# A graph network's node and last stages: three buffer slots, three lags, and stores moved to ScalarE's queue

**Profile.** The page is one execution under the profiler, slowest core; times in us unless marked ns, Lnnn a source line. Parts: engine busy times, 40 slices in busy tenths (PEclk is TensorE's granted clock), DMA queues, the critical chain, the costliest instruction groups (busy, mean ns, idle before and its releaser), DMA issues.

```text
span 5143.3 us, 34802 instructions
## 1 busy us (share of the span) xinstructions
PE 1616.2 (31%) x8230; PEld 1356.3 (26%) x8230; DVE 2746.3 (53%) x5257; ACT 997.8 (19%) x1421; POOL 3069.9 (60%) x2679
## 2 busy tenths in 40 slices
PE   0116342242554413322504256587000145200000
PEld 0015331232444412322404145587000033200000
DVE  7771167572125675014656601576887355677265
ACT  0003210011222201211201023354023022233000
POOL 2777677777752257776787777321057776077422
PEclk9999996685775655555958678776555566555555
DMA  3131211003555511122110056553145611000233
GB/s 133 25 129 34 78 33 26 21 16 113 217 216 196 193 47 29 38 58 53 30 25 17 15 177 223 214 205 133 69 148 174 191 23 21 0 14 16 75 122 116
DMA packets 176243, 471.12 MB, mean 92 GB/s; under 512 B 57174, under 2 KB 73695, under 8 KB 176112
## 3 DMA queue, kind: packets, MB, share of 16 engines
q1 hardware_dynamic: 72752, 296.79, 16.8%
q0 software_dynamic: 83200, 81.09, 7.5%
q10 hardware_dynamic: 20160, 91.76, 4.3%
HBM read 257.09 MB, written 220.92 MB: 93 GB/s over the span
## 4 chain that ended last, share of the span: by engine, by line
POOL 44%; DVE 20%; issue 16%; PE 9%; DMA 6%; ACT 4%; DVEq 1%; SPq 0%; ACTq 0%; POOLq 0%
POOL arena L645 25%; POOL corr_dram L674 13%; PE ps L1022 6%; DVE arena L1317 6%; POOL agg_dram L690 5%; DVE pool_b L1317 3%; DVE pool_a L1317 3%; DVE scratch L1326 2%; DMA agg_dram<-arena 2%; DVE small L1326 2%; PE ps L1145 2%; DMA pool_a<-in_x 1%; DMA pool_b<-in_x 1%; POOL small L700 1%; DVE arena L1663 1%
## 5 line engine op out<-in xcount | busy, mean ns | idle before, releaser
L674 POOL DMA_INDIRECT corr_dram<-arena,out_i x800 | 874.2, 1093 | 260.3 <-issue 260.3
L1317 DVE TENSOR_TENSOR arena<-arena 128x40 f32<-128x40 f32 (+5 forms) x551 | 328.5, 615 | 1181.9 <-ACT arena L718 1085.4
L718 ACT ACTIVATE tr<-ps 128x256 f32<-128x256 f32 (+1 forms) x760 | 383.2, 511 | 1461.8 <-PE ps L1059 853.8
L700 POOL TENSOR_TENSOR small<-small,power 128x20 f32<-128x20 f32 x60 | 211.6, 3526 | 746.7 <-DVEq L1311 746.7
L645 POOL DMA_INDIRECT arena<-pair_dram,pair_i x400 | 458.5, 1146 | 162.4 <-issue 127.4
L645 POOL DMA_INDIRECT arena<-point_dram,src_i x200 | 235.8, 1179 | 264.5 <-DMA point_dram<-pool_b 203.9
L690 POOL DMA_INDIRECT agg_dram<-arena,out_i x200 | 242.4, 1212 | 228.0 <-DVEq L1311 164.7
L1317 DVE TENSOR_TENSOR pool_b<-pool_b 128x128 f32<-128x128 f32 (+1 forms) x1275 | 316.6, 290 | 22.2
L645 POOL DMA_INDIRECT arena<-in_x,dst_i x200 | 203.8, 1019 | 151.1 <-DVEq L1311 90.5
L1022 PE MATMUL ps<-base_w,tr 128*128 128x256 f32 x800 | 232.3, 437 | 105.9 <-ACT tr L718 105.9
L645 POOL DMA_INDIRECT arena<-point_dram,dst_i x200 | 224.5, 1122 | 60.9 <-issue 60.9
(11 more groups left out here) (291 smaller groups left out, 4845.4 us busy)
## 6 DMA issues: line engine op xcount, KB each, us to landing
arena<-corr_dram SPq DMA_DIRECT2D x80, 640.0 KB, 5.6
corr_dram<-pool_a SPq DMA_DIRECT2D x40, 640.0 KB, 8.1
u_dram<-arena ACTq DMA_DIRECT2D x40, 640.0 KB, 6.7
r_dram<-arena ACTq DMA_DIRECT2D x40, 640.0 KB, 8.7
pair_dram<-arena SPq DMA_DIRECT2D x20, 820.0 KB, 3.4
corr_dram<-arena,out_i POOLq DMA_INDIRECT x800
xc_dram<-arena ACTq DMA_DIRECT2D x20, 640.0 KB, 9.9
pool_a<-u_dram SPq DMA_DIRECT2D x20, 640.0 KB, 5.2
```

The costliest lines, as they stand in the source:

```text
L674: gp.indirect_dma_start(corr_dram[d], bass.IndirectOffsetOnAxis(ap=out_i[d][0:P, t:t + 1], axis=0), G[d][:, t, 0:D], None, bounds_check=li ...
L700: GP.tensor_tensor(small[0:P, 4 + s, :], small[0:P, 2 + s, :], power[0:P, 1:2].broadcast_to([P, CN]), ALU.pow).then_inc(ph["rstd"], 1)
L718: return A.activation(dst, src, ACT.Copy)
L1317: link(V.tensor_tensor(o, x, y, op), w)
```

**Timings so far.**

- time, median of 3: 5137.35 us (5134.63 to 5138.42)
- profiled execution: 5145.06 us, span 5143.3 us
- PE / PEld busy: 1616.2 us (31%) / 1356.3 us (26%)
- DVE busy: 2746.3 us (53%)
- ACT busy: 997.8 us (19%)
- POOL busy: 3069.9 us (60%)
- chain that ended last: POOL 44%, DVE 20%, issue 16%, PE 9%, DMA 6%, ACT 4%
- DMA: 471.12 MB, mean 92 GB/s

**Task.**

```python
def _gnn_layer(l, h):                       # L0, two layers
    feats = [_gat(h, gat_W[l, r], ..., rels[r]) for r in range(4)]
    comb = concatenate([h] + feats, axis=1)
    z = tanh(comb @ mlp_W1[l] + mlp_b1[l]) @ mlp_W2[l] + mlp_b2[l]
    z = z + h
    return (z - mean(z)) / sqrt(var(z) + EPS) * ln_g[l] + ln_b[l]
...
# L1: hyperbolic layer, here what follows the aggregation
x = expmap(agg, x)                          # agg: sum over a node's edges
t = logmap0(x)
t = (t - mean(t)) / sqrt(var(t) + 1e-05) * ln_g + ln_b
x = expmap0(t)
x = expmap0(relu(logmap0(x)))
...
x = _layernorm(x + L0(x, edges, edge_weight))
x = _layernorm(x + L1(x, edge_weight1, edges, ...))
```

**Patch.** In layer 0's node stage the three loaded tiles have three slots instead of two, so a load waits for the chunk three before it; layer 1 keeps two. In the path without edges the stores to `rv_dram` and `agg_dram` are issued by ScalarE, and SyncE only loads. In the last stage the rows have four slots, the other loaded tile and the output tile three; VectorE takes chunk c's sum and centring, then chunk c-2's product with the root, then chunk c-1's variance; the output is stored from ScalarE's queue; the first three loads of `x0_dram` no longer wait for the scatters. The loops concerned are unrolled, except `no_edges` and `scaled` on VectorE.

```diff
-        NODE = runs(sems("node", ("tr", "trc", "mm", "u", "th", "z", "sq", "red", "var", "rstd", "h", "y"), ("uin", "rin")), L,
...
+                         var=NCHUNK, rstd=NCHUNK, h=NCHUNK))
+        s_node_u = [sem(f"s_node_u{k}") for k in range(3)]
+        s_node_r = [sem(f"s_node_r{k}") for k in range(3)]
+        RING = (3, 2)
...
-        FIN = sems("fin", ("w", "sq", "var", "rstd", "rows"), ("load", "store"))
+        FIN = sems("fin", ("w", "sq", "var", "rstd", "rows"))
+        s_fin_load = [sem(f"s_fin_load{k}") for k in range(3)]
+        s_fin_store = [sem(f"s_fin_store{k}") for k in range(3)]
...
-        n_us = [[pool_slots[0][0], area(10 * CN * D, CN, D)], [pool_slots[0][0], pool_slots[1][1]]]
-        n_z = [pool_slots[0][1], pool_slots[1][0]]
-        n_f = [area(SPARE + s * CN * D, CN, D) for s in range(2)]
+        n_us = [[pool_slots[0][0], area(10 * CN * D, CN, D), area(11 * CN * D, CN, D)], [pool_slots[0][0], pool_slots[1][1]]]
+        n_z = [pool_slots[0][1], pool_slots[1][0], area(13 * CN * D, CN, D)]
+        n_f = [area(SPARE + s * CN * D, CN, D) for s in range(2)] + [area(14 * CN * D, CN, D)]
...
-        f_x, f_5, f_q, f_o = ([area((2 * k + s) * CN * D, CN, D) for s in range(2)] for k in range(4))
+        f_x = [unit(scratch[0:P, k * CN * D:(k + 1) * CN * D]) for k in range(3)] + [area(0, CN, D)]
+        f_5 = [area((1 + k) * CN * D, CN, D) for k in range(3)]
+        f_o = [area((4 + k) * CN * D, CN, D) for k in range(3)]
+        f_q = [area((7 + k) * CN * D, CN, D) for k in range(2)]
...
         def sp_node(sp, l):
             ph = NODE[l]

+            n = RING[l]
+
             def load_u(c):
-                if c >= 2:
-                    sp.wait_ge(ph["tr"], ph.upto("tr", groups_done(l, c - 2, False)))
-                    sp.wait_ge(ph["u"], ph.upto("u", c - 1))
-                sp.dma_start(flat(n_us[l][c % 2]), chunk(u_dram, c, D, CN)).then_inc(ph["uin"][c % 2], 16)
+                if c >= n:
+                    sp.wait_ge(ph["tr"], ph.upto("tr", groups_done(l, c - n, False)))
+                    sp.wait_ge(ph["u"], ph.upto("u", c - n + 1))
+                sp.dma_start(flat(n_us[l][c % n]), chunk(u_dram, c, D, CN)).then_inc(s_node_u[c % n], 16)

             def load_f(c):
-                sp.dma_start(flat(n_f[c % 2]), chunk(corr_dram[1], c, D, CN)).then_inc(ph["uin"][c % 2], 16)
+                sp.dma_start(flat(n_f[c % n]), chunk(corr_dram[1], c, D, CN)).then_inc(s_node_u[c % n], 16)

             def load_r(c):
-                if c >= 2:
-                    sp.wait_ge(ph["h"], ph.upto("h", c - 1))
-                sp.dma_start(flat(n_z[c % 2]), chunk(r_dram, c, D, CN)).then_inc(ph["rin"][c % 2], 16)
+                if c >= n:
+                    sp.wait_ge(ph["h"], ph.upto("h", c - n + 1))
+                sp.dma_start(flat(n_z[c % n]), chunk(r_dram, c, D, CN)).then_inc(s_node_r[c % n], 16)

             if l == 0:
                 sp.wait_ge(s_zeroed, 16 * 2 * NCHUNK)
             for c in range(2):
...
+            if n > 2:
+                load_u(2)
             sp.wait_ge(s_scattered[1], 16 * TE * (l + 1))
-            for c in range(2):
+            for c in range(n):
                 load_f(c)
+            if n > 2:
+                load_r(2)
...
-                if 2 <= c + 1 < NCHUNK:
-                    load_u(c + 1)
-                    load_f(c + 1)
+                if n <= c + n - 1 < NCHUNK:
+                    load_u(c + n - 1)
+                    load_f(c + n - 1)
                 if c >= 2:
-                    if c < NCHUNK:
-                        load_r(c)
+                    if n <= c + n - 2 < NCHUNK:
+                        load_r(c + n - 2)
...
-            def store(s, c):
-                hold(sp, "sp", ph["rv"], c + 1)
-                sp.dma_start(chunk(rv_dram, c, D, CN), flat(half_sq[s])).then_inc(ph["store"][s], 16)
             for s in range(2):
                 load(s, s)
-            with sp.Fori(0, NCHUNK // 2 - 1) as it:
-                for s in range(2):
-                    store(s, it * 2 + s)
-                    hold(sp, "sp", ph["sq"], it * 2 + s + 1)
-                    load(s, it * 2 + s + 2)
-            for s in range(2):
-                store(s, NCHUNK - 2 + s)
+            for c in range(2, NCHUNK):
+                sp.wait_ge(ph["sq"], c - 1)
+                load(c % 2, c)
             for s in range(2):
                 sp.wait_ge(ph["store"][s], 16 * NCHUNK // 2)
             sp.wait_ge(ph["sq"], NCHUNK)
...
-            def load2(s, c):
-                sp.dma_start(flat(half_sq[s]), chunk(rv_dram, c, D, CN)).then_inc(ph["load2"][s], 16)
-
-            def store2(s, c):
-                hold(sp, "sp", ph["x5"], c + 1)
-                sp.dma_start(chunk(agg_dram, c, D, CN), flat(half_sq[s])).then_inc(ph["store2"][s], 16)
-            for s in range(2):
-                load2(s, s)
-            with sp.Fori(0, NCHUNK // 2 - 1) as it:
-                for s in range(2):
-                    store2(s, it * 2 + s)
-                    sp.wait_ge(ph["store2"][s], it * 16 + 16) if isinstance(it, int) else hold(sp, "sp", ph["store2"][s], it * 16 + 16)
-                    load2(s, it * 2 + s + 2)
-            for s in range(2):
-                store2(s, NCHUNK - 2 + s)
+            for c in range(NCHUNK):
+                if c >= 2:
+                    sp.wait_ge(ph["store2"][c % 2], 16 * (c // 2))
+                sp.dma_start(flat(half_sq[c % 2]), chunk(rv_dram, c, D, CN)).then_inc(ph["load2"][c % 2], 16)

         def sp_final(sp):
             ph = FIN
+
+            def load_x(c):
+                if c >= 4:
+                    sp.wait_ge(ph["rows"], c - 3)
+                sp.dma_start(flat(f_x[c % 4]), chunk(x0_dram, c, D, CN)).then_inc(s_fin_load[c % 3], 16)
+
+            def load_5(c):
+                if c >= 3:
+                    sp.wait_ge(ph["w"], c - 2)
+                sp.dma_start(flat(f_5[c % 3]), chunk(agg_dram, c, D, CN)).then_inc(s_fin_load[c % 3], 16)
+
+            sp.wait_ge(NA["x5"], NCHUNK)
+            for c in range(3):
+                load_x(c)
             sp.wait_ge(HE["scattered"], 16 * TE)
-
-            def load(s, c):
-                sp.dma_start(flat(f_x[s]), chunk(x0_dram, c, D, CN)).then_inc(ph["load"][s], 16)
-                sp.dma_start(flat(f_5[s]), chunk(agg_dram, c, D, CN)).then_inc(ph["load"][s], 16)
-
-            def store(s, c):
-                hold(sp, "sp", ph["rows"], c + 1)
-                for rows, tile in outer_parts(out, flat(f_o[s]), c, D, CN):
-                    sp.dma_start(rows, tile).then_inc(ph["store"][s], 16)
-            for s in range(2):
-                load(s, s)
-            with sp.Fori(0, NCHUNK // 2 - 1) as it:
-                for s in range(2):
-                    hold(sp, "sp", ph["rows"], it * 2 + s + 1)
-                    load(s, it * 2 + s + 2)
-                    store(s, it * 2 + s)
-            for s in range(2):
-                store(s, NCHUNK - 2 + s)
-            for s in range(2):
-                sp.wait_ge(ph["store"][s], 32 * NCHUNK // 2)
+            for c in range(NCHUNK):
+                load_5(c)
+                if c >= 3:
+                    load_x(c)
...
-                    A.activation(n_us[l][c % 2], n_us[l][c % 2], ACT.Tanh).then_inc(ph["th"], 1)
...
+                act.dma_start(chunk(rv_dram, c, D, CN), flat(half_sq[s])).then_inc(NA["store"][s], 16)
+            for c in range(NCHUNK):
+                body(c // 2, c % 2, c)
             act_sqrt(act, (sc[5], sc[3]), (sc[7], sc[4]))
             act_tanh(act, sc[3], sc[1])
+            for c in range(NCHUNK):
+                act.wait_ge(NA["x5"], c + 1)
+                act.dma_start(chunk(agg_dram, c, D, CN), flat(half_sq[c % 2])).then_inc(NA["store2"][c % 2], 16)
...
-            steps(act, NCHUNK, lambda it, s, c: act_square(act, FIN, "w", "sq", c + 1, f_q[s], f_x[s]))
+            for c in range(NCHUNK + 2):
+                if c < NCHUNK:
+                    act.wait_ge(FIN["w"], c + 1)
+                    if c >= 2:
+                        act.wait_ge(FIN["var"], c - 1)
+                    A.activation(f_q[c % 2], f_x[c % 4], ACT.Square).then_inc(FIN["sq"], 1)
+                if c >= 2:
+                    act.wait_ge(FIN["rows"], c - 1)
+                    for rows, tile in outer_parts(out, flat(f_o[(c - 2) % 3]), c - 2, D, CN):
+                        act.dma_start(rows, tile).then_inc(s_fin_store[(c - 2) % 3], 16)
+            for c in range(NCHUNK - 3, NCHUNK):
+                act.wait_ge(s_fin_store[c % 3], 32 * (c // 3 + 1))
...
-                    pe_turn(pe, ph, q, PAIRS[j], n_us[l][c % 2], 8 * j)
...
                 def u_rows(c):
-                    s = c % 2
-                    dve.wait_ge(ph["uin"][s], ph.upto("uin", 32 * (c // 2 + 1)))
+                    s = c % RING[l]
...
                 def z_rows(c):
-                    s = c % 2
```

(104 more changed lines are left out.)

**Effect.** New time over old: 0.978, so faster.

| | before | after |
|---|---|---|
| time, median | 5137.89 us (5134.63 to 5141.63, 4 runs) | 5023.42 us (5021.69 to 5031.23, 4 runs) |
| ratio | | 0.978, 95% interval 0.9763 to 0.9797 |
| span of the profiled execution | 5143.3 us | 5020.0 us |
| node stage of layer 0, to its last store landed | 1541.61 to 1841.63: 300.0 us | 1540.08 to 1838.18: 298.1 us |
| scaling loop (`scaled`; first store issued to last landed) | 3970.13 to 4093.85: 123.7 us | 3970.35 to 4073.65: 103.3 us |

The two profiled executions lie 123.3 us apart, the medians 114.5; the profiled execution before, with 5145.06 us, lies 7 us above its median. Up to rounding the 123.3 are 100.0 in the last stage, 20.4 in the scaling loop and 3.2 in the edge stage, less 0.2 by which the scaling loop began later.

The account below looks back on a forecast made before the run. The prediction took the last stage as one serial chain per chunk, with VectorE idle for the square and root. Terms 103 + 10 + 4 + 2 = 119 us gave 5018 us, range 5000 to 5042.

Parts of the forecast that it names:

- the last stage: Last stage: three lags hide root and square, period falls from 15.62 to 10.1 us, stage 322 to 219, gain 103 us.
- the scaling loop: Scaling loop, path without edges: stores freed of waiting for the other slot's store save 1 to 2 us a pair, some 10.
- `no_edges`: Loop before the scaling loop: half of the 8.0 us of waits on loads into one slot comes back, 4 us.
- gaps between instructions: Last stage: after the change, some 0.8 us a chunk between instructions, on top of VectorE's own 9.29 us.
- The strongest rival: Last stage: three 640 KB transfers a chunk on two queues, over 16 us a chunk, about 5150 us; slower given 0.02.
- Layer 0's node stage: Layer 0's node stage: a load of the residual rows costs 3.7 us once; 2 us taken as gain.

**Why the prediction was right in its time and its last stage, and wrong in two terms.**

**The time.** Forecast were 5018 us, with a range of 5000 to 5042, and a faster kernel; measured are 5023.42 us, 114.5 us less than before, where the sum of the terms was 119. Between the two profiled executions it is 123.3 us. That the sum came so near is in part luck: the last stage gave 3 us less than forecast, the scaling loop 10 us more, `no_edges` 4 us less, and the edge stage 3 us that nobody had forecast.

**The last stage: right, and the main cause.** The forecast said that VectorE's product with the root, taken two chunks late, would hide the root and the square, and that the stage would fall from 322 to 219 us at a period of 10.1 us. It took 221.8 us at a period of 10.23. This stage holds 100 of the 123 us between the two profiled executions. With VectorE's order of one lag put back and all else as changed, the stage took 307.8 us and the kernel 5106.8: the lags are 86 us of it. The waits of VectorE for the root and the square were 113.1 us before and 7.6 us after.

**What the forecast had put to the lags and was not theirs.** It set the gaps between instructions after the change at 0.8 us a chunk (0.89 came: 10.23 less 186.86 / 20 of work) and did not ask what part of the old period was the looped waits. With VectorE's and ScalarE's loops of this stage unrolled in the kernel before, and nothing else, the period fell from 15.62 to 14.89 us, the stage from 321.8 to 308.7 us and the kernel by 0.32% (ratio 0.9968, 0.9959 to 0.9978). So 13 us of the stage's 100 are the unrolling.

**What the change was about in words, loads free of waits on stores, gave the last stage nothing.** With three lags and the output stored from SyncE's queue, behind the loads, the stage took 221.83 us against 221.80. The loads had not been late before either: after the first, VectorE's long waits in this stage were for the root and the square. The added slots, the second queue and the early loads together gave at most 1 us while the stage had one lag (307.75 us with them, 308.68 without), though three lags need the slots to hold the rows.

**The strongest rival, three transfers a chunk that land too slowly: did not come.** At 10.23 us a chunk the DMA engines are busy 48% of the stage at 167 GB/s, where the scaling loop reaches 275 GB/s.

**The scaling loop: a step that failed.** The forecast took it that SyncE held each store back by 1.1 us behind the other slot's store, and that freeing it would give some 10 us, the lower end of its 1 to 2 us a pair. The loop gained 20.4 us (123.7 to 103.3), all of it on the chain: the edge blocks began 20.2 us earlier. The reading was wrong in the row it rests on. The store in question was issued at 4007.62 and its product had ended at 4006.46; but the other slot's store had been issued at 4000.57 and landed after 5.70 us, at 4006.27, before the product ended. (In the chunks that follow the first two, the landing came at most 0.35 us behind the product's end.) SyncE first issued the load into the slot just freed; the chain and the timeline of the kernel before show it:

```profile
4000.57 5.70 DMA agg_dram<-arena
```

```profile
4006.59 0.34 SPq L560 DMA_DIRECT2D arena<-rv_dram  x1
```

The store came 1.03 us behind that load. The price was not the length of the delay, but that the load went ahead of the store: a store of 640 KB then landed after 5.5 us, the next one could be issued only when it had landed, and the products came every 6.4 us. Set free, each store was issued 0.12 us after its product, mostly ahead of the next load; it landed after 3.3 us, the load after 5.2, and a pair of chunks took 10.65 us. Three runs show that it is the order of issue. With the stores back on SyncE behind the loads, in unrolled code, the loop took 123.7 us and a store 6.1. With ScalarE's queue for the stores but each store held behind the one before it, which lets the next load go first, the loop took 124.3 us and a store 6.0 us. With everything on SyncE's single queue but issued as two loads, two stores, two loads, it took 101.5 us and a store 3.1 us. The Trainium skill, "DMA: Bandwidth & Descriptors", section "Issuing engines are not separate DMA queues", has it that transfers of several issuing engines share the same 16 DMA engines and that starting them from more engines only saves issue time; the runs agree with it, since one queue gave 101.5 or 123.7 us and two gave 103.3 or 124.3, by the order alone. The 20.4 us came from the order that moving the stores changed, not from a second queue. Why the transfer issued later is the one that is held up was not settled.

**`no_edges`: 4 us forecast, none seen; the other step that failed.** The forecast wanted half of VectorE's 8.0 us of waits for the loads into one slot. After the change 6.3 us are left, and the missing 1.7 us stand as a wait of the same instructions for VectorE's own reduction before them. VectorE was busy 150.7 us of the same 180 us window before and 150.8 us after. The load could not start sooner: before the change it was issued at 3850.44 us, 0.24 us after the end (3850.20) of ScalarE's second square of the chunk that held its slot, and that square is what it still waits for after the change. The term failed because it priced a wait by its length without asking what the load itself waited for.

**Layer 0's node stage: the size came, the cause is not shown.** Forecast were 2 us, seen 1.9 (300.0 to 298.1 us). The one wait of 3.7 us for the residual rows is gone, but a wait of 2.0 us for the root has come in the same stage, and the wait for the first chunk behind the scatters stayed (17.4 before, 18.1 us after). The stage differs as much between executions: with its two slots of before and only the last stage unrolled it took 298.4 us, and with three slots, in the other five runs, 298.5 to 299.7 us. Nor did the gain last: `no_edges` loaded its first chunk at 3766.89 us before and at 3767.50 us after.

**What was not forecast.** The edge stage took 3.2 us less though nothing in it changed. In the other five runs that keep the rest of the change it took 722.1 to 736.1 us, so a single pair of traces says little about it. Its first block took 70.9 us at a granted TensorE clock of 0.57 before and 63.7 us at 0.66 after; its second 71.7 us at 0.62 and 75.5 us at 0.57. The windows view after, these two blocks (the clock is the third figure from the end):

```profile
4073.70:4137.40 63.70, 32.82 (x145) 22.76 (x145) 37.83 (x119) 17.71 (x24) 51.93 (x39) 0.66 0.18 37
4137.40:4212.90 75.50, 40.18 (x145) 29.85 (x145) 42.13 (x119) 17.71 (x24) 59.05 (x55) 0.57 0.16 25
```

The same 145 matmuls take 32.82 us at the higher mean clock and 40.18 us at the lower. Its cause was not isolated.

**What to carry to other kernels.**

When a chunk's chain goes through three engines and the last of them waits for the other two, count the waits for each releaser in that stage: 113 us of waits for the root and the square were nearly the whole gain of the lags, and the second queue added nothing to it. In a loop that both loads and stores through two slots, look at which is issued first when a slot comes free, the load into it or the other slot's store, before counting queues: the distances of the consumer's instructions show it (even, or in pairs). An order that issues both stores ahead of the next load fixes it, where two free queues only allow it. Short stages of many cross-engine waits are worth unrolling: 13 us for 20 chunks here.

**What the runs showed of the hardware that was not expected.**

Of a 640 KB load and a 640 KB store in flight together, the one issued later took longer. Stores issued up to 1.2 us behind a load landed after 4.6 to 6.6 us, stores issued at least 0.3 us ahead of one after 3.1 to 3.9 us; the loads changed the other way and less (medians of 5.2 to 5.7 us in step, that is with both slots' stores issued one behind the other and then both loads, against 4.6 to 4.9 us out of step, a load and then the other slot's store). The loop moved 275 GB/s in step and 224 GB/s out of step, with the DMA engines 83% and 73% busy. With two free queues the step is not held: the same loop took 101.6, 103.3 and 112.8 us in three kernels. A wait in a loop, against a register's value and with the counter increment that the program puts behind it, cost 0.2 to 0.3 us more than the same wait against a constant in unrolled code (the square 1.62 and 1.42 us, the root 4.05 to 4.13 and 3.82 us).
